# Attention scores of a macaron block: queries and keys in two float32r parts, two heads in the halves of the PE rows

### What does this kernel compute?

```python
x = x + 0.5 * ffn(layernorm(x))
x = x + attn(layernorm(x))
x = x + 0.5 * ffn(layernorm(x))

# attn, B, S, D = 4, 1024, 256; 16 heads of 16 columns
q, k, v = x @ w_q.T, x @ w_k.T, x @ w_v.T
mem_out = retrieve(q, memories, memory_norms)       # elu(q) + 1 against 4 memories of 256x256
scores = einsum('bhqd,bhkd->bhqk', qh, kh) * hd ** -0.5
scores = where(causal, scores, -1e9)
local_out = einsum('bhqk,bhkd->bhqd', softmax(scores), vh)
g = sigmoid(gate)
return (g * mem_out + (1.0 - g) * local_out) @ w_o.T
```

### Which lines change?

Queries and keys are stored as two float32r parts in place of three bf16 parts, with three products of parts in place of six: 48 partition rows (50 with the maximum's two rows) for one head. Heads of even number lie in partitions 0 to 63 and heads of odd number in 64 to 127. A unit of the first pass now holds matmuls of one half only; the number of units (36 per group), of matmuls and of columns stays. The order is still made by the list schedule, with other constants. The middle and low parts that ScalarE and GpSimd made in the projections are gone, VectorE writes the low part itself, and GpSimd no longer splits the maximum. GpSimd fills 32 partition rows of K with ones in each half, ahead of K's loads, in place of three rows.

```diff
@@ -41,16 +41,17 @@
 SCALE = float(HD) ** -0.5
 GROUPS, GH = 4, 4
 BT = S // P
-PARTS = 6 * HD
-ROWS = PARTS + 3
+PARTS = 3 * HD
+ROWS = PARTS + 2
+HALF = 64
 VW = 2 * HD
 MASKED = -1.0e30
 UP = 4
 UW = F // UP
 RAW = 8
 
-Q_ROWS = (0, 0, 0, 1, 1, 2)
-K_ROWS = (0, 1, 2, 0, 1, 0)
+Q_ROWS = (0, 1, 0)
+K_ROWS = (0, 0, 1)
 
 
 class Tally:
...
@@ -88,19 +89,26 @@
 
 def score_units():
 
+
     out = []
-    for qt in range(BT):
-        out.append((qt, 0, GH, qt, 1, 3))
-        four, two, one = qt // 4 * 4, qt % 4 // 2 * 2, qt % 2
-        out += [(qt, h, 1, 0, 4, 0) for h in range(GH) if four]
-        out += [(qt, h, 2, four, 2, 1) for h in range(0, GH, 2) if two]
-        out += [(qt, 0, GH, four + two, 1, 2)] * one
+    for i in range(2):
+        for ts in ((0, 1), (2, 3)):
+            out += [(i, j, 0, 2, ts, 1, 3) for j in range(2)]
+            if i:
+                out += [(i, j, p, 1, (t,), 4, 0) for t in ts for p in range(2) for j in range(2)]
+            if ts[0]:
+                out += [(i, j, 0, 2, (t,), 2, 1) for t in ts for j in range(2)]
+                out += [(i, j, 0, 2, (1, 3), 1, 2) for j in range(2)]
     return out
+
+
+def first_key(qt, slot):
+    return (0, qt // 4 * 4, qt - 1, qt)[slot]
 
 
 UNITS = score_units()
 NU = len(UNITS)
-NU0 = sum(u[0] < CT for u in UNITS)
+NU0 = sum(u[0] == 0 for u in UNITS)
 MX = CT * GH
 SLOTS = 4
...
@@ -268,8 +276,8 @@
             return isinstance(c, int) and c == CHUNKS - 1
 
 
-        q_parts = nc.dram_tensor("q_parts", [3, D, TOK], BF16, kind="Internal").ap()
-        k_parts = nc.dram_tensor("k_parts", [3, D, TOK], BF16, kind="Internal").ap()
+        q_parts = nc.dram_tensor("q_parts", [2, D, TOK], F32, kind="Internal").ap()
+        k_parts = nc.dram_tensor("k_parts", [2, D, TOK], F32, kind="Internal").ap()
         v_dram = nc.dram_tensor("v_groups", [B, GROUPS, P, BT, GH * VW], F32, kind="Internal").ap()
         o_dram = nc.dram_tensor("o_groups", [B, GROUPS, P, BT, GH * HD], F32, kind="Internal").ap()
 
...
@@ -341,8 +348,8 @@
             Q, K, Vg = ([None] * GROUPS for _ in range(3))
 
             def slot(g):
-                Q[g] = sb(f"Q{g}", [P, 2, GH, CW], BF16, r)
-                K[g] = sb(f"K{g}", [P, GH, S], BF16, r)
+                Q[g] = sb(f"Q{g}", [P, 2, 2, CW], F32R, r)
+                K[g] = sb(f"K{g}", [P, 2, S], F32R, r)
                 Vg[g] = sb(f"Vg{g}", [P, BT, GH * VW], F32, r)
 
             for g in range(1, GROUPS):
@@ -353,8 +360,7 @@
             slot(0)
             part_mx = sb("part_mx", [P, 2, 2 * MX, SLOTS], F32, r)
             rmx = sb("rmx", [P, 2, 2 * MX], F32, r)
-            mx_rest = sb("mx_rest", [CT * GH, 2, P], F32, r)
-            mx_part = [sb(f"mx_{n}", [CT * GH, 2, P], BF16, r) for n in "hml"]
+            mx_part = pair("mx", [CT * GH, 2, P], r)
             rden = sb("rden", [P, 2, CT * GH], F32, r)
 
 
...
@@ -707,10 +711,10 @@
                 k = b * 2 + cc
                 for o in range(2 * DK):
                     dst = q_parts if o < DK else k_parts
-                    for s, done in enumerate((ph_done, pm_done, pl_done)):
+                    for s, done in enumerate((ph_done, pl_done)):
                         sp.wait_ge(done.sem, done.after(k * 4 + o))
                         sp.dma_start(dst[s, (o % DK) * P:(o % DK + 1) * P, bass.ds(b * S + cc * CW, CW)],
-                                     part[s][:, o, :]).then_inc(part_out[o].sem, 16)
+                                     part[s][:, o, :].bitcast(F32)).then_inc(part_out[o].sem, 16)
                 for t in range(CT):
                     sp.wait_ge(v_free.sem, v_free.after(k * CT + t))
                     sp.dma_start(v_dram[b, :, :, cc * CT + t, :].rearrange("g p e -> p g e"),
...
@@ -721,15 +725,18 @@
 
                 done = stack_in[g].sem
 
-                def rows_of(parts, s, t0, n):
+                def rows_of(parts, s, j, t0, n):
                     v = parts[s, g * GH * HD:(g + 1) * GH * HD, bass.ds(b * S + t0, n)]
-                    return v.rearrange("(h d) t -> d h t", h=GH)
-
-                for i in range(6):
-                    rows = slice(i * HD, (i + 1) * HD)
-                    for qc in range(2):
-                        sp.dma_start(Q[g][rows, qc, :, :], rows_of(q_parts, Q_ROWS[i], qc * CW, CW)).then_inc(done, 16)
-                    sp.dma_start(K[g][rows, :, :], rows_of(k_parts, K_ROWS[i], 0, S)).then_inc(done, 16)
+                    return v.rearrange("(p j d) t -> j d p t", j=2, d=HD)[j]
+
+                for i in range(3):
+                    for j in range(2):
+                        rows = slice(j * HALF + i * HD, j * HALF + (i + 1) * HD)
+                        for qc in range(2):
+                            sp.dma_start(Q[g][rows, qc, :, :].bitcast(F32),
+                                         rows_of(q_parts, Q_ROWS[i], j, qc * CW, CW)).then_inc(done, 16)
+                        sp.dma_start(K[g][rows, :, :].bitcast(F32),
+                                     rows_of(k_parts, K_ROWS[i], j, 0, S)).then_inc(done, 16)
                 sp.dma_start(Vg[g][:, :, :], v_dram[b, g, :, :, :]).then_inc(done, 16)
 
             with sp.Fori(0, B - 1) as b:
...
@@ -754,13 +762,16 @@
                 for g in range(GROUPS):
                     sp.dma_start(o_in[:, :, g, :], o_dram[b, g, :, cc * CT:(cc + 1) * CT, :]).then_inc(ffn2.o_in.sem, 16)
 
-            def max_rows(b, g, i):
+            def max_rows(b, g, i, rest_done):
 
                 G = b * GROUPS + g
-                for s, done in enumerate((mh_done, mm_done, ml_done)):
-                    sp.wait_ge(done.sem, done.after(2 * G + i))
-                    dst = Q[g][PARTS + s:PARTS + s + 1, i, :, :].rearrange("o h (t q) -> o (h t) q", q=P)
-                    sp.dma_start(dst, mx_part[s][:, i, :]).then_inc(mrow_in[i].sem, 16)
+                for s in range(2):
+                    sp.wait_ge(*(ring_free.sem, rest_done) if s else (mh_done.sem, mh_done.after(2 * G + i)))
+                    for j in range(2):
+                        row = j * HALF + PARTS + s
+                        dst = Q[g][row:row + 1, i, :, :].rearrange("o p (t q) -> o (p t) q", q=P)
+                        sp.dma_start(dst.bitcast(F32), mx_part[s][j * 2 * CT:(j + 1) * 2 * CT, i, :].bitcast(F32)
+                                     ).then_inc(mrow_in[i].sem, 16)
 
             def core_turn(b, last=False):
                 plan = turns(last)
...
@@ -838,8 +854,20 @@
             pool.wait_ge(ffn1.d_ready.sem, ffn1.d_ready.after(CHUNKS * CT - 1))
             pool.wait_ge(mwo_ready.sem, mwo_ready.after(DK * MEM - 1))
             pool.memset(va[:, :, :, HD:VW], 1.0).then_inc(va_ones, 1)
-            pl_done.give(pool)
             sl_done.give(pool)
+
+            def ones(g):
+
+                for j in range(2):
+                    pool.wait_ge(k_ones, 2 * g + j)
+                    pool.memset(K[g][j * HALF + HALF // 2:(j + 1) * HALF, :, :].bitcast(F32), 1.0).then_inc(k_ones, 1)
+
+            pool.wait_ge(va_ones, 1)
+            for j in range(2):
+                if j:
+                    pool.wait_ge(k_ones, 1)
+                pool.memset(K[0][j * HALF + HALF // 2:(j + 1) * HALF, :, :].bitcast(F32), 1.0).then_inc(k_ones, 1)
+            pool.wait_ge(k_ones, 2)
 
             def project_chunk(b, cc):
                 k = b * 2 + cc
...
@@ -854,12 +882,6 @@
                     sig_lo(o)
                 if cc == 0:
                     pool_rstd(pool, k + (CHUNKS + 1))
-                for o in range(2 * DK):
-                    pool.wait_ge(pm_done.sem, pm_done.after(k * 4 + o))
-                    pool.wait_ge(part_out[o].sem, part_out[o].after(k - 1))
-                    apart(pool)
-                    pool.tensor_tensor(part[2][:, o, :], rest[:, o, :], part[1][:, o, :],
-                                       ALU.subtract).then_inc(pl_done.sem, 1)
 
             project_chunk(0, 0)
             project_chunk(0, 1)
...
@@ -872,18 +894,9 @@
             pool.wait_ge(am_done.sem, am_done.after(2 * B * BT - 1))
             for t in part_out + va_out:
                 pool.wait_ge(t.sem, t.after(2 * B - 1))
-            for g in range(GROUPS):
-                pool.memset(K[g][PARTS:ROWS, :, :], 1.0).then_inc(k_ones, 1)
-
-            def core_maxrows(b, g, i, done):
-                m = 2 * (b * GROUPS + g) + i
-                pool.wait_ge(ring_free.sem, done)
-                pool.wait_ge(mrow_in[i].sem, mrow_in[i].after(b * GROUPS + (g - 1)))
-                apart(pool)
-                pool.tensor_copy(mx_part[1][:, i, :], mx_rest[:, i, :]).then_inc(mm_done.sem, 1)
-                pool.wait_ge(mm_done.sem, mm_done.after(m))
-                pool.tensor_tensor(mx_part[2][:, i, :], mx_rest[:, i, :], mx_part[1][:, i, :],
-                                   ALU.subtract).then_inc(ml_done.sem, 1)
+            for g in range(1, GROUPS):
+                ones(g)
+            pool.wait_ge(k_ones, 2 * GROUPS)
 
```

(96 more changed lines are left out.)

### What did one profiled run look like?

How to read it: one execution, slowest core, us unless ns; L and a number is a source line. 1 busy time by engine, 2 the same in 40 slices (tenths; PEclk the granted TensorE clock), 3 DMA queues, 4 the chain that set the end, 5 groups by cost and what they waited for, 6 DMA issues and landing times.

```text
span 1368.6 us, 26011 instructions
## 1 busy us (share of the span) xinstructions
PE 1277.3 (93%) x8296; PEld 889.9 (65%) x8296; DVE 790.6 (58%) x1568; ACT 576.5 (42%) x916; POOL 397.1 (29%) x560
## 2 busy tenths in 40 slices
PE   6999999986988997699999989999998999999998
PEld 5888888885766774344434444444443888888987
DVE  5333333446767768588878877888882333433431
ACT  4222222433234230266656655666657333222222
POOL 3233333324224224122222222222222332322233
PEclk9999999998999998699999999999999999999999
DMA  8000000004223724844444443556100111100100
GB/s 277 1 0 0 0 0 0 1 5 149 78 81 106 167 92 67 119 62 81 71 72 72 71 85 67 87 80 89 27 9 25 39 31 31 31 26 20 31 16 16
DMA packets 90197, 78.10 MB, mean 57 GB/s; under 512 B 27904, under 2 KB 79104, under 8 KB 89856
## 3 DMA queue, kind: packets, MB, share of 16 engines
q1 hardware_dynamic: 90112, 76.98, 26.9%
HBM read 47.19 MB, written 29.36 MB: 56 GB/s over the span
## 4 chain that ended last, share of the span: by engine, by line
PE 85%; DVE 6%; issue 4%; ACT 2%; DMA 1%; SPq 1%; DVEq 0%; POOL 0%; POOLq 0%; ACTq 0%
PE big L501 33%; PE bank L527 13%; PE bank L1482 11%; PE bank L1450 9%; PE big L1467 9%; PE bank L501 5%; PE bank L1447 2%; PE bank L482 2%; ACT PT L1047 1%; DVE part_mx L1246 1%; DVE X L1208 1%; DVE xn L472 1%; PE bank L1495 1%; DMA Vg<-v_groups 1%; PE bank L543 0%
## 5 line engine op out<-in xcount | busy, mean ns | idle before, releaser
L1246 DVE TENSOR_REDUCE part_mx<-bank 128x1 f32<-128x512 f32 (+2 forms) x576 | 365.1, 685 | 94.9 <-PE bank L1450 93.8
L1047 ACT ACTIVATE PT<-big 128x1024 f32<-128x1024 f32 (+3 forms) x384 | 298.8, 810 | 247.0 <-PE big L1467 243.9
L661 POOL TENSOR_TENSOR gT_l<-gated,gT_h 128x512 fp32r<-128x512 f32 x128 | 167.3, 1307 | 361.7 <-ACT gT_h L576 361.1
L617 DVE TENSOR_TENSOR gated<-silu,big 128x512 f32<-128x512 f32 x128 | 88.0, 687 | 225.7 <-PE big L501 212.9
L1467 PE MATMUL big<-Q,K 99*128 99x512 bf16 (+3 forms) x768 | 189.8, 331 | 19.4 <-issue 15.5
L1450 PE MATMUL bank<-K,Q 96*128 96x128 bf16 (+2 forms) x1280 | 203.4, 269 | 4.1 <-DVE part_mx L1246 2.1
L895 POOL TENSOR_SCALAR_AFFINE_SELECT PT<-PT 128x256 f32<-128x256 f32 x256 | 103.6, 408 | 354.5 <-ACT PT L1047 351.6
L582 ACT ACTIVATE silu<-big 128x512 f32<-128x512 f32 x128 | 76.5, 598 | 288.0 <-PE big L501 288.0
L1450 PEld LDWEIGHTS bank<-K,Q 96*128 96x128 bf16 x1280 | 100.9, 99 | 141.5 <-DVE part_mx L1246 83.8
L1482 PE MATMUL bank<-PT,Vg 128*32 128x512 f32 (+3 forms) x1536 | 166.3, 505 | 1.5 <-ACT PT L1047 1.3
L527 PE MATMUL bank<-wd_h,gT_h 128*128 128x256 f32 x512 | 145.9, 285 | 0.4 <-POOL gT_l L661 0.4
(11 more groups left out here) (151 smaller groups left out, 1905.2 us busy)
## 6 DMA issues: line engine op xcount, KB each, us to landing
Q<-q_parts SPq DMA_DIRECT2D x192, 64.0 KB, 4.7
K<-k_parts SPq DMA_DIRECT2D x96, 128.0 KB, 5.2
v_groups<-va SPq DMA_DIRECT2D x32, 256.0 KB, 3.1
Vg<-v_groups SPq DMA_DIRECT2D x16, 512.0 KB, 7.3
X<-in_x SPq DMA_DIRECT2D x8, 512.0 KB, 9.5
o_groups<-Lg SPq DMA_DIRECT2D x16, 256.0 KB, 2.1
o_in<-o_groups SPq DMA_DIRECT2D x32, 128.0 KB, 2.4
out<-X SPq DMA_DIRECT2D x8, 512.0 KB, 2.9
```

Source lines behind the costliest of these rows:

```text
L617: dve.tensor_tensor(gated[:, j % 2, :], silu[:, j % 2, :], half(2 + j % 2), ALU.mult).then_inc(f.mul_done.sem, 1)
L661: pool.tensor_tensor(gT[1][:, j, :], gated[:, j % 2, :], gT[0][:, j, :].bitcast(F32), ALU.subtract).then_inc(f.lo_done.sem, 1)
L1047: act.activation(PT[:, h0:h0 + 2, 0:w], st[:, :, 0:w], ACT.Exp, scale=SCALE).then_inc(p_done.sem, 1)
L1246: dve.tensor_reduce(part_mx[:, g % 2, col:col + (nh - 1) * CT + 1:CT, slot], s, AX.X, ALU.max).then_inc(ring_free.sem, 1)
```

### How fast was the old version?

| | before |
|---|---|
| time, median of 3 (lowest to highest) | 1369.22 us (1368.5 to 1369.23) |
| the profiled execution's own time | 1370.57 us |
| its span | 1368.6 us |
| mean granted TensorE clock | 0.968 |
| PE busy, 8296 matmuls | 1277.3 us (93%) |
| PEld (weight load) busy | 889.9 us (65%) |
| DVE busy | 790.6 us (58%) |
| ACT busy | 576.5 us (42%) |
| POOL busy | 397.1 us (29%) |
| share of TensorE in the chain that ended last | 85% |

### What was expected?

TensorE was taken as the limit in attention. Per group, 3.9 and 0.4 us saved by overlap less 2.6 us for float32r net 1.7 us, 27 us in all: 1369 - 27 = 1342 us, range 1300 to 1392 us.

### What happened to the run time?

Change in run time: +3.3%.

The changed kernel is slower: 1417.38 us as a median (1412.12 to 1447.35) against 1369.22 us, a ratio of 1.033 with a 95% interval of 1.028 to 1.038. The forecast was 1342 us.

A forecast was written before the change was run, and what follows sets the result against it.

The forecast's parts named there:

- That the two halves run together: Second scores pass: a pair's two heads run together, half of 7.9 us goes, 3.9 us a group; first pass 0.4 us more.
- The price of float32r: First pass, 48 matmuls of 128 columns a group: 110 ns each against 55 in bf16, 2.6 us more; no loss at 256 columns.
- The named way to a slower kernel: float32r at 128 columns costs four passes, 213 ns against 55: 3.3 us more a group, about 1422 us; chance a quarter.
- halves that do not overlap: Scores matmuls in attention: the two row halves do not run together at all, giving about 1410 us; no separate chance given.
- That VectorE sets no limit yet: Attention: VectorE works 25.3 of 30.3 us a group, unchanged, so even free matmuls could return only 5 us a group.
- That the projections gain nothing: Projections: ScalarE and GpSimd lose middle and low parts, not TensorE work, and new K fills stand in the way; counted zero.

### Why was the prediction wrong?

**The main cause of the outcome is TensorE's granted clock, which the sum took as unchanged. That is the step that failed.** The forecast priced every matmul from rows at full clock. The kernel before ran with a mean clock of 0.968, the changed one with 0.943 in an execution of 1410 us: 161 us at the half level against 88 (span x (1 - clock) x 2), and half of the difference, 37 us, is lost work (an estimate). That is nearly all of the 42 us between those two executions. The cause is the number of partition rows that the scores matmuls use, 48 or 50 in place of 96 or 99. After the wait for loads at the start of attention TensorE was busy 40 of 40 us and the clock stayed at 0.50; in the kernel before it was full again within 40 us. With all scores in one half of the rows, the changed kernel kept the half clock for all of attention and took 1900 us; the kernel before, cut to 48 of its rows and with nothing of the change in it, took 1684 us at a clock of 0.778; the changed kernel over all 128 rows had 0.972, and over the full 64 rows of each half 0.960 and 1391.5 us. The Trainium skill, TensorE: Matmul & The Clock Gate, section "Part 1: The HAM clock gate", says that the gate follows how busy the array has recently been; here TensorE was busy for 897 of 900 us at the lower level and for 118 of 120 us at the full one, so the trace does not bear out time busy alone, and the measurement decides.

**Where the clock falls.** Two places are common to the kernels before and after. One is the start of attention, where TensorE waits for loads; the other is the step to the next batch, where it has no matmul for 3 to 4 us. The kernel before was back at full clock within 10 us of such a step. The same kernel with 48 rows fell at one, and was at the lower level for the 620 us that were left of attention. The changed kernel also fell at 630 us, with no wait ahead of it, and what sets off such a fall stays open.

**That the two halves run together: right.** Matmuls of different halves start 10 ns apart or less in the trace. The Trainium skill, same page, section "Part 3: Packing small matmuls — row/col tiling", gives about 4 ns between such starts, and the trace agrees within its 10 ns steps. Forecast were 3.9 us of the second pass and 0.4 us more for a group, 4.3 us. Between the changed kernel over the 64 rows of each half (31.2 us) and over all 128 rows (34.0 us), both at full clock, a group differed by 2.7 us, and that is what was left after the cost of the next paragraph.

**A cost that the sum lacked: going from matmuls over 128 rows to matmuls over a half, and back.** The mask's matmul before a diagonal unit (a first-pass unit on the causal diagonal) uses 128 rows. From it to the first score matmul it takes 0.32 us with 48 rows, in bf16 and in float32r alike, against 0.22 us with 96, and the way from matmuls over 48 rows to the mask takes 0.09 us more than to one of their own kind. With 48 rows and bf16 alone, the kernel before took 32.2 us a group at full clock against 30.4. Those 1.8 us are missing from the forecast, and the eight masks of a group make 1.5 of them; added to the 2.7 us that were left they make 4.5 us, close to the 4.3 us of the forecast (an estimate, since the two numbers come from different kernels). The Trainium skill, TensorEngine Tiling (Array Packing), section "Key Properties", says that changing the tiling mode drains the engine; the 0.10 us one way and 0.09 us the other agree with that.

**The price of float32r: right in kind, too small.** 110 ns in place of 55 were forecast for 128 columns, 2.6 us a group, and nothing for wider matmuls. With the narrow ones alone fed from bf16, a group took 29.0 us in place of 31.3: 2.3 us, and the program about 50 us less. But over all 128 rows, without overlap and without the switch to a half, the changed kernel took 34.0 us a group against the 30.4 of the kernel before, 3.6 us more. The 1.3 us beyond the narrow matmuls no run takes apart; float32r at the wider sizes and the new order are both in them. The named way to a slower kernel, four passes at 213 ns, did not happen: four narrow matmuls took 0.59 us, with the step to the next mask in it. That it gave 1422 us, and halves that do not overlap 1410 us, close to the 1417 us measured, is chance.

**That VectorE sets no limit yet: right.** It had 83 of 100 us busy at full clock before and after. **That the projections gain nothing: wrong, on the safe side.** In the changed kernel, which has no middle and low parts for ScalarE and GpSimd to make, the memory part ended 16 us earlier, and 12 us were left at the first mask of attention.

Together, at full clock: 3.6 us more and 2.7 us less make attention 0.9 us a group slower, 14 us in all, against 12 us gained ahead of it. So at full clock the change would be a draw, and not the 27 us faster of the forecast; the clock makes it 3.3% slower. Of the 75 us between forecast and result, those 27 us are terms of the sum at full clock, and nearly all of the other 48 are the clock. Why executions of one kernel differ (0.911 to 0.944) stays open. No run had both the overlap and the few rows with the clock of the kernel before, so the 37 us rest on the estimate above and on the 26 us that came back with the filler rows.

### What carries over to other kernels?

Where TensorE is the limit, packing a matmul's work into fewer rows can lose more in granted clock than it saves in columns: read the clock of the stretch before and after, and try whether filler rows bring it back. Count the matmuls over all rows that stand between those over a half, as each switch costs time both ways, and price a type change at every width in use, the narrowest first. A gain worked out from rows at full clock holds only if the change leaves the clock alone.

### What did the runs show of the hardware?

- A fully busy TensorE ran at half clock for 900 us with matmuls over 48 and 50 rows of one half (and the wider ones between them), and came back within some 45 us of the same kind of fall when all scores matmuls used 128 rows. With both halves in use in turn, 48 rows each, it took 89 us.
- With 96 rows the clock was full again within 10 us of a 3.0 us wait; in the same kernel with 48 rows it was at the lower level for 620 us behind one of 3.4 us.
- With 64 rows a half, 14 to 16 of them fillers, the mean clock was 0.960 against 0.911 to 0.944.
- A matmul over 48 rows started 0.32 us after one of 512 columns over 128 rows, against 0.22 us for one over 96 rows.
- Four float32r matmuls of 128 columns took 0.59 us up to the next mask, and 48 of them in a group cost 2.3 us more than in bf16.
- 94 more matmuls of 512 columns at the start, in a wait, did not keep the clock: it was at 0.50 for the 100 us that followed.
